# A transformer decoder in two streams: exponentials and values in halves, single projections as steps, expert weights by the piece, a written order of all steps

**Profile.** One profiled execution on the slowest core, in us unless ns is written; L12 is line 12 of the kernel. 1 busy time (PEld: TensorE's weight loads), 2 busy tenths in 40 slices (PEclk: granted clock), 3 DMA queues, 4 the chain that ended last, 5 costly groups with the idle time before them and its releaser, 6 DMA issues.

```text
span 143.5 us, 3978 instructions; the slowest of 8 cores (136.4 to 143.5 us)
## 1 busy us (share of the span) xinstructions
PE 134.5 (94%) x1723; PEld 98.0 (68%) x1723; DVE 60.8 (42%) x177; ACT 41.2 (29%) x115; POOL 23.2 (16%) x62
## 2 busy tenths in 40 slices
PE   6999999997999999899999999999999999999960
PEld 2675787776888999789887588577678546554620
DVE  7034335532103576865686373152142531233122
ACT  4040433136210563854024123313414501100100
POOL 8101001272001341415034011000010100010001
PEclk9999999998555799999999999999999999999999
DMA  3558537544564545562000000000000000000000
GB/s 44 105 112 136 137 61 203 136 102 132 146 195 146 173 143 152 154 151 75 0 5 0 5 0 5 0 5 0 7 0 5 0 0 0 5 18 0 0 0 18
DMA packets 8167, 9.23 MB, mean 64 GB/s; under 512 B 2763, under 2 KB 4310, under 8 KB 8150
## 3 DMA queue, kind: packets, MB, share of 16 engines
q1 hardware_dynamic: 8150, 8.98, 24.5%
HBM read 8.85 MB, written 0.13 MB: 63 GB/s over the span
## 4 chain that ended last, share of the span: by engine, by line
PE 77%; issue 11%; ACT 7%; DVE 3%; POOLq 0%; POOL 0%; DVEq 0%
PE f_ps L563 43%; PE s_ps L563 32%; ACT f_PT L978 3%; ACT s_PT L978 1%; PE f_ps L783 1%; PE f_ps L811 1%; DVE s_pick L1195 0%; POOLq L292 0%; PE s_ps L811 0%; ACT f_V L967 0%; ACT s_Vc L967 0%; POOL f_rstd L1349 0%; PE f_ps L836 0%; DVE s_wsum L1190 0%; DVE s_x L1158 0%
## 5 line engine op out<-in xcount | busy, mean ns | idle before, releaser
L563 PE MATMUL s_ps<-nothing 128*128 128x256 bf16 (+1 forms) x85 | 16.6, 337 | 1.2 <-DVE nothing L1268 1.2
L563 PE MATMUL f_ps<-nothing 128*128 128x256 bf16 x91 | 15.1, 297 | 0.0
L563 PEld LDWEIGHTS s_ps<-nothing 128*128 128x128 bf16 x85 | 9.2, 114 | 5.2 <-issue 2.2
L1349 POOL TENSOR_TENSOR f_rstd<-f_var,neghalf 128x1 f32<-128x1 f32 x6 | 3.3, 551 | 54.0 <-DVE f_var L1153 54.0
L563 PEld LDWEIGHTS f_ps<-nothing 128*128 128x128 bf16 x91 | 9.7, 110 | 1.7
L1349 POOL TENSOR_TENSOR s_rstd<-s_var,neghalf 128x1 f32<-128x1 f32 x6 | 3.3, 548 | 35.2 <-DVE s_var L1153 35.2
L1108 DVE TENSOR_REDUCE s_mx<-s_ps 128x16 f32<-128x1024 f32 x4 | 4.9, 1226 | 8.1 <-PE s_ps L563 8.1
L563 PE MATMUL f_ps<-tw_sb,f_gdiag 128*32 128x512 f32 x64 | 7.5, 597 | 0.0
L563 PE MATMUL s_ps<-tw_sb,s_gdiag 128*32 128x512 f32 x64 | 7.5, 597 | 0.0
L1108 DVE TENSOR_REDUCE f_mx<-f_ps 128x16 f32<-128x1024 f32 x4 | 4.9, 1226 | 5.1 <-PE f_ps L563 5.0
L1265 DVE TENSOR_TENSOR s_mW<-s_ps,base 128x512 f32<-128x512 f32 x4 | 2.8, 691 | 8.3 <-PE s_ps L563 8.3
(11 more groups left out here) (311 smaller groups left out, 269.3 us busy)
## 6 DMA issues: line engine op xcount, KB each, us to landing
tw_sb<-in_ff_tw SPq DMA_DIRECT2D x16, 256.0 KB, 3.3
w_sb<-in_moe_w SPq DMA_DIRECT2D x8, 256.0 KB, 4.4
sq<-in_squares SPq DMA_DIRECT2D x4, 256.0 KB, 3.8
base<-in_ff_w SPq DMA_DIRECT2D x2, 256.0 KB, 2.7
sq<-in_squares SPq DMA_DIRECT2D x2, 128.0 KB, 3.5
mask_i<-in_mask SPq DMA_DIRECT2D x1, 128.0 KB, 4.5
gw_sb<-in_gw2r SPq DMA_DIRECT2D x1, 128.0 KB, 3.6
f_xT<-in_xT SPq DMA_DIRECT2D x1, 64.0 KB, 2.5
```

The lines of the kernel that those rows point to most:

```text
L563: return nc.tensor.matmul(o, lhsT, rhs, start=start, stop=stop, skip_group_check=True)
L1349: tt(s.rstd[:, :], s.var[:, :], neghalf[:, :], ALU.pow).then_inc(s.sem["pw"], 1)
```

**Timings so far.**

- median of 3 runs: 144.46 us
- lowest and highest: 143.25 and 144.52 us
- the profiled execution: 145.26 us
- its span on the slowest core (core 4): 143.5 us
- spans of the 8 cores: 136.4 to 143.5 us
- TensorE (PE) busy: 134.5 us, 94%
- VectorE, ScalarE, GpSimd busy: 60.8, 41.2, 23.2 us
- products with zeros on core 4: 176 (27 of them at the head, until 7.9 us)

**Reference program.**

```python
x = _layernorm(x + self_attention_causal(x))               # a0: softmax(q k / sqrt(8)) v, @ Wo + bo
x = _layernorm(x + cross_attention(x, ctx, mask))          # c0
x = _layernorm(x + experts(x))                             # m0: top 2 of 8, relu(x W1)^2 W2, all 8 computed
x = _layernorm(x + retention(x))                           # r1: rotary q, k; (q k / sqrt(8) * decay) v, gated by silu
x = _layernorm(x + cross_attention(self_attention(x), ctx))# s1, c1
x = _layernorm(x + generated_ffn(x))                       # f1: W1, W2 mixed from 8 templates for each sequence
```

**Modification.**

- The exponential `ex`, the decay product `dm` of the retention and the products with the values `pv` are each two steps of two PSUM banks.
- The projections of the self attentions and of the retention, one step `proj` before, become `projk`, `projq`, `projv` and `gatep`, each with its own waits.
- The expert weights are loaded earlier, and expert i waits only for its own piece (`piece`); the loads ahead of the feed-forward's templates keep about three transfers under way; biases, turn tables and the retention's squares come in another order.
- `planned()`, its margins and `FILL` are gone. `ORDER` lists all steps of both streams as text, and a `+n` puts n products with zeros of 256 columns ahead of a TensorE step: 128 in all. Ahead of everything stand 16 of 512 columns, one in each of the eight banks and eight in the last.
- One of the causal masks (bank 2) moves from the step `mask` to `sc`.

```diff
-LOADS = {"xT": 2600, "a0qk": 4700, "a0vo": 5200, "ctx": 7300, "c0": 9300, "mask": 10000, "bo": 9500, "bias": 11500, "moe_g": 12000,
-         "s1": 14500, "c1": 16500, "turn": 23000, "late": 27000, "moe_1": 28500, "moe_2": 29500, "r1": 31500, "f1": 33000,
-         "gen1": 58000, "gen2": 60000}
+LOADS = {"xT": 3300, "a0qk": 4900, "a0vo": 5500, "ctx": 7500, "c0": 9000, "bo": 9000, "mask": 10300, "moe_g": 11800,
+         "moe_1.0": 11500, "moe_2.0": 13000, "s1": 14000, "moe_1.1": 15500, "moe_2.1": 17000, "c1": 18000, "bias": 18500,
+         "moe_1.2": 20000, "moe_2.2": 21500, "turn": 21500, "r1": 22500, "moe_1.3": 24000, "moe_2.3": 25500, "late": 26500,
+         "f1": 28500, "gen1": 58000, "gen2": 60000}
...
-          (("ex", l, 0), "ACT", 1030, [("sub", l, 0)]),
-          (("pv", l, 0), "PE", 930, [("ex", l, 0), ("ve", l, 0)]),
-          (("rc", l, 0), "DVE", 260, [("pv", l, 0)]),
-          (("y", l, 0), "DVE", 350, [("rc", l, 0)]),
-          (("yt", l, 0), "PE", 220, [("y", l, 0)]),
+          (("sub", l, 0), "PE", 450, [("mte", l, 0)])]
+    for n in range(2):
+        o += [(("ex", l, n), "ACT", 560, [("sub", l, 0)]),
+              (("pv", l, n), "PE", 470, [("ex", l, n), ("ve", l, 0)])]
...
+ORDER = """
+0.a0.projq 0.a0.projk 1.a0.projk 0.a0.projv 1.a0.projv 0.a0.kme 0.a0.qe 0.a0.ve 0.a0.mask 1.a0.projq 1.a0.ve 1.a0.kme 0.a0.sc 0.a0.mx 1.a0.qe 1.a0.xb
+1.a0.mask 1.a0.sc 1.a0.mx 0.a0.mt 0.a0.xb 0.a0.mte 0.a0.sub+4 0.a0.ex 1.a0.mt+2 1.a0.mte 0.a0.ex.1 0.a0.pv+3 1.a0.sub 0.a0.pv.1 0.c0.kv 1.a0.ex
...
+0.c0.xb 1.a0.xt 1.a0.xte 1.c0.projq+4 0.c0.mx 1.c0.qe 0.c0.mt+4 1.c0.xb 1.c0.mask 0.c0.mte 0.c0.sub+4 1.c0.sc 1.c0.mx 0.c0.ex 0.c0.pv 0.c0.ex.1
+0.c0.pv.1 0.c0.rc 0.in.prep1+3 0.c0.y 0.in.small 1.c0.mt 0.c0.res 0.in.sigx 0.c0.yt+1 0.in.sig 1.c0.mte 0.c0.yte 1.c0.sub 0.c0.op 0.c0.ln1 1.c0.ex
...
+1.f1.gc 1.f1.gt 0.f1.add1.1 0.f1.u 1.f1.gd 1.f1.gen1 1.f1.gen1.1 0.f1.gelu 1.f1.add1 1.f1.bias1 0.f1.gen2.1 1.f1.add1.1 0.f1.add2 0.f1.add2.1
+1.f1.gen2 1.f1.u 1.f1.add2 1.f1.gen2.1 0.f1.out 1.f1.res 1.f1.add2.1 0.f1.ln1 1.f1.gelu 1.f1.out 1.f1.ln1 0.f1.pw 1.f1.pw 0.f1.ln2 1.f1.ln2 0.f1.store
+1.f1.store
+"""
+
...
+def sequences():
+
+    engines = {(w,) + key: engine for w in range(STREAMS) for key, engine, *_ in steps_of(w) if key[0] != "load"}
+    order, zeros = {e: [] for e in ENGINES}, {}
+    for token in ORDER.split():
+        token, _, count = token.partition("+")
+        w, l, name, *number = token.split(".")
+        op = int(w), name, l, int(number[0]) if number else 0
+        order[engines.pop(op)].append(op)
+        zeros[op] = int(count or 0)
+    assert not engines
+    return order, zeros
...
-        WARM = 8
-        FILL = 0.7
...
             sp.dma_start(sq[:, 4:8, :], squares[:, 4:8, :]).then_inc(loaded["c0"], 16)
+            sp.dma_start(bo[:, :], rows[0:512].rearrange("(n p) -> p n", p=128), allow_slow_non_contiguous=True).then_inc(loaded["bo"], 16)
             sp.dma_start(mask_i[:, :], mask.rearrange("b k -> (b k)").partition_broadcast(128)).then_inc(loaded["mask"], 16)
             sp.wait_ge(g.loaded["xT"], 16)
-            sp.dma_start(bo[:, :], rows[0:512].rearrange("(n p) -> p n", p=128), allow_slow_non_contiguous=True).then_inc(loaded["bo"], 16)
             sp.dma_start(g.ctxT[:, :], ctxT_d[1]).then_inc(g.loaded["ctx"], 16)
-            sp.dma_start(col[:, :], cols).then_inc(loaded["bias"], 16)
+            sp.wait_ge(f.loaded["ctx"], 16)
+            sp.dma_start(w1_sb[:, 0:2, :], moe_w1[:, 0:2, :]).then_inc(loaded["moe_1"], 16)
+            sp.dma_start(wg_sb[:, :], moe_g).then_inc(loaded["moe_g"], 16)
             sp.wait_ge(loaded["c0"], 16)
-            sp.dma_start(wg_sb[:, :], moe_g).then_inc(loaded["moe_g"], 16)
+            sp.dma_start(w2_sb[:, 0:4, :], moe_w2[:, 0:4, :]).then_inc(loaded["moe_2"], 16)
             sp.wait_ge(loaded["mask"], 16)
             sp.dma_start(sq[:, 12:16, :], squares[:, 12:16, :]).then_inc(loaded["s1"], 16)
-            a, b = c1_at["cos"][0], c1_at["sin"][1]
-            sp.dma_start(trig[:, :, :].rearrange("p a k -> p (a k)"), consts1[:, a:b]).then_inc(loaded["turn"], 16)
-            sp.wait_ge(loaded["moe_g"], 16)
-            sp.dma_start(sq[:, 16:20, :], squares[:, 16:20, :]).then_inc(loaded["c1"], 16)
             for n, b in enumerate(("bv_r", "bv_s", "bv_c", "bg_r")):
                 a = r_at[b][0]
                 row = rows[a:a + D].rearrange("(o n) -> o n", o=1)
...
-            def fill(who, op):
+            def fill(who, count):
                 for other in (1 - who, who):
-                    if held[other]:
+                    if count and held[other]:
                         bank, at = held[other]
-                        for _ in range(int(FILL * min(idle[op], 3000) / 107)):
+                        for _ in range(count):
                             mm(streams[other].ps[:, bank, at:at + 256], nothing[:, 0:128], nothing[:, 0:256], start=False, stop=False)
                         return
...
-                    if idle[who, name, l, i] > 200:
-                        fill(who, (who, name, l, i))
+                    fill(who, zeros.get((who, name, l, i), 0))
...
+                    if name in ("projk", "projq") and l == "r1":
+                        n = 0 if name == "projk" else 1
+                        mm(ps[:, n, 0:GT], W(("r1k", "r1q")[n]), s.xT[:, :], start=True, stop=True)
+                        mm(ps[:, n, GT:2 * GT], wturn[:, 1 - n, :], s.xT[:, :], start=True, stop=True).then_inc(s.sem[name], 1)
+                    elif name == "projk":
+                        mm(ps[:, 1, 256:256 + GT], W(l + "k"), s.xT[:, :], start=True, stop=True).then_inc(s.sem["projk"], 1)
+                    elif name == "projq":
+                        at = ps[:, 0 if l in SELF else 2, 256:256 + GT]
+                        weights, source = (wqo[:, :], s.yT) if l == "c1" else (W(l + "q"), s.xT)
+                        mm(at, weights, source[:, :], start=True, stop=True).then_inc(s.sem["projq"], 1)
+                    elif name == "projv" and l == "r1":
+                        values(s, 2, 0, s.xT, W("r1v"), rowv[:, 0, :]).then_inc(s.sem["projv"], 1)
+                    elif name == "projv":
+                        values(s, 2, 256, s.xT, W(l + "v"), None).then_inc(s.sem["projv"], 1)
+                    elif name == "gatep":
+                        mm(ps[:, 3, 0:D], s.xT[:, :], W("r1g"), start=True, stop=False)
+                        mm(ps[:, 3, 0:D], onesr[:, :], rowv[:, 3, :], start=False, stop=True).then_inc(s.sem["gatep"], 1)
                     elif name == "kv":
...
-                        if due := w.done(s, before, l):
+                        if due := w.done(s, before, l, i):
                             pe.wait_ge(s.sem[before], due.count)
                         if due := w.done(s, "ve", l):
                             pe.wait_ge(s.sem["ve"], due.count)
                         V_ = s.Vc if l in CROSS else s.V
                         wide = 2 * HD if l == "r1" else 2 * HD + 2
-                        for n in range(H // 2):
+                        for n in range(4 * i, 4 * i + 4):
...
-                            if due := w.load("moe_1"):
-                                pe.wait_ge(loaded["moe_1"], due.count)
                         else:
                             if due := w.done(s, "relu", l, i - 2):
                                 pe.wait_ge(s.sem["relu"], due.count)
+                        if due := w.piece("moe_1", i // 2):
+                            pe.wait_ge(loaded["moe_1"], due.count)
...
-            for _ in range(WARM):
+            for s in streams:
+                for n in range(4):
+                    mm(s.ps[:, n, :], nothing[:, 0:128], nothing[:, :], start=True, stop=True)
+            for _ in range(8):
                 mm(streams[1].ps[:, 3, :], nothing[:, 0:128], nothing[:, :], start=True, stop=True)
...
-                        fn(o, ps[:, :, 256:512], ACT.Exp, scale=SCALE).then_inc(s.sem["ex"], 1)
+                        fn(o[:, 2 * i:2 * i + 2], ps[:, 2 * i:2 * i + 2, 256:512], ACT.Exp, scale=SCALE).then_inc(s.sem["ex"], 1)
...
-                        banks = lambda a: a[:, :, :, :].rearrange("p (g n) b q -> p g (n b q)", n=2)
-                        tt(banks(s.PT), ps[:, :, 256:512], banks(DT), ALU.mult).then_inc(s.sem["dm"], 1)
+                        banks = lambda a: a[:, 4 * i:4 * i + 4, :, :].rearrange("p (g n) b q -> p g (n b q)", n=2)
+                        tt(banks(s.PT), ps[:, 2 * i:2 * i + 2, 256:512], banks(DT), ALU.mult).then_inc(s.sem["dm"], 1)
```

More of the change, by code:

```diff
@@ L72, in attention @@
     if l in SELF:
[L73 to L77, removed]
-    else:
-        o += [(("projq", l, 0), "PE", 220, [x, w] + ([("prep3e", "in", 0)] if l == "c1" else [])),
-              (("qe", l, 0), "ACT", 280, [("projq", l, 0)])]
+        free = [("kme", "c1", 0), ("ve", "c1", 0)] if l == "s1" else []
@@ new lines, in attention @@
+        o += [(("projk", l, 0), "PE", 215, [x, w] + free),
```

(112 more changed lines are left out.)

148 lines of the change are left out of this document (69 added, 79 removed).

**Forecast.** TensorE was taken to carry most of the chain, with its clock the largest single loss. 144.5 - 6.5 (clock) - 1.5 (halved exponentials) - 0.5 (small waits) = 136.0 us, range 131.5 to 142.5.

**Effect.** New time over old: 0.919, so faster.

| | before | after |
|---|---|---|
| median | 144.46 us | 132.14 us |
| lowest to highest of 4 runs | 143.25 to 144.52 us | 131.31 to 133.01 us |
| the profiled execution, and its span on the slowest core | 145.26, 143.5 us | 133.01, 131.2 us |
| spans of the 8 cores | 136.4 to 143.5 us | 128.4 to 131.2 us |
| zero products between the steps (beside those at the head) | 149 | 125 in the trace (128 in the text) |

The time after is 0.919 of the time before, with an interval of 0.903 to 0.934. Such a ratio leaves out executions in which one half of the chip's cores lagged behind the other at a lower granted clock, or which took over 1.5% longer than the fastest. Both profiled executions are 1.8 us longer than the span of their slowest core.

A forecast was written before the change was run, and what follows sets the result against it.

The forecast's parts named there:

- The clock would give 6.5 us, as no core would fall any more: First cross attention: closing TensorE's gap keeps every core's clock up, likeliest at somewhat better than even odds; minus 6.5 us.
- A gap in TensorE's work makes the clock fall: Core 4, first cross attention: a 1.03 us exponential leaves TensorE nothing to do; half clock for 13.5 us costs about 6.7.
- Halved exponentials and tighter single steps give 1.5 and 0.5 us: Exponentials on the chain, 6.2 us: halving nets 1.5 us; single projections and written order trim TensorE's small waits, 0.5 us.
- Halving helps by itself: Exponentials on the chain: halving removes at most 3.1 of 6.2 us, second starts give some back; 1.5 us counted.
- The head stays as it is: Kernel start: 16 products of 512 columns take at half clock about what the old 27 took; no change.
- Earlier expert weights free nothing: Expert weight loads: loading earlier gains nothing, as the chain holds no load.
- The strongest way to a slower kernel: two falls, 147 us: Two clock falls at other places: 142.5 plus about 6 us, less other gaps' returns, about 147 us; slower had chance 0.07.

**Why the prediction came near, and which steps of it were wrong.**

The time was forecast at 136.0 us, in 131.5 to 142.5, and came at 132.14 us. The direction was right and the size too small: 8.5 us forecast, 12.3 us measured. The main cause is the written order of the steps of the two streams. With the old planner back and everything else of the change kept, the kernel takes 143.54 us. A core that keeps its clock then needs 134.3 us from the first projection on, instead of 122.3 us with the written order and 129.8 us before the change. This stretch, from the first projection to the end, is called the body here. That the forecast came near is partly luck: it gave the clock too much and the shorter body far too little.

1. *The clock would give 6.5 us, as no core would fall any more.* The place was right, the size not quite. In the profiled executions the falls cost the slowest core 5.74 us before and 1.58 us after, which is 4.2 us. The forecast took half of the fall's length, 6.7 us, and checked it by the distance of 7.0 us between two cores. But 1.3 us of this distance lie at the head, where one core starts its first projection at 7.94 us and the other at 6.69. And a fall of 13.7 us cost less than half its length, probably because 5.1 us of it were padding. In two of the four runs after no core fell, and they took 131.3 us; in the others a short fall was left, and they took 133.0 us. Two moves in the old order, which put the exponential of the first cross attention under the scores of the other stream, saved 4.5 us by themselves (139.99 us), though the body became 0.6 us longer.
2. *A gap in TensorE's work makes the clock fall.* Only partly. That the two moves against the gap took the long falls away speaks for it. But before the change seven of the eight cores stood idle for the same 0.86 us in this place, and three of them fell while four did not; the eighth, which fell too, stood idle for less at a time (0.26 and 0.38 us). Nor was TensorE without work during that exponential, as the forecast has it: on the slowest core two turning products ran, 0.49 us. After the change three cores fell to 0.50 at 34.0 us though TensorE was busy for all of the 4 us before, in part with narrow products (18 columns in the values, one in the preparations); the other five ran the same products and didn't fall. That fall takes 3.4 us instead of 13.7. What picks the cores and sets the length of a fall stays open. The Trainium skill, "TensorE: Matmul & The Clock Gate", in the table of "Why this matters for your kernels", traces drops in mid-kernel to idle gaps of TensorE; by that rule these three cores would not fall, their traces disagree, and the traces decide.
3. *Halved exponentials and tighter single steps give 1.5 and 0.5 us.* This is the term that was mis-sized: instead of 2.0 us, the body of a core that keeps its clock is 7.5 us shorter. It was priced by the exponentials on the chain, 6.2 us, of which at most half could go. But the chain counts as TensorE's work the products with a tile of zeros that pad its waits. Before, they filled 22.4 us of the body (149 of them), and TensorE stood idle for another 8.3 us. After, it is 20.3 us (125) and 4.3 us. The same useful products took 1.4 us less as well, 97.7 instead of 99.1 us. So 4.0 of the 7.5 us are idle time, 2.1 us padding and 1.4 us the products themselves. With the planner back, padding and idle time were 31.4 and 5.2 us, and by the times of the signals in the trace all but about 3 us of that padding stood where TensorE had to wait anyway. This wait for other engines is the slack that the better order closes.
4. *Halving helps by itself.* It doesn't. With the exponential, the decay product and the products with the values halved in the kernel before, and the order left to its planner, the kernel took 148.11 us, 3.6 us more, though it had only short falls: the body was 8.4 us longer, with 227 zero products between the steps, and the second stream came 16 us later to its first cross attention. Under the written order the halves are worth 1.9 us of body. With whole exponentials there, the kernel takes 141.01 us, and its slowest core falls to half clock from 18 to 28 us and from 93 to 103 us. What the halves do can be read on ScalarE in the first attention. The maxima of the other stream pass between the two halves, at 14.77 us; behind a whole exponential they start at 15.34 us, and TensorE waits 0.89 us for them. Halves also leave banks of PSUM free: an exponential over two banks lets TensorE write the values of the same stream into another bank, at 14.93 us, while the second half runs from 14.93 to 15.53 us. The Trainium skill, "PSUM — Partial Sum Buffer", section "PSUM bank collisions raise a hardware error", says that two engines may not touch one bank at a time in the same 32 partitions, even at different columns; no run here shows a collision.
5. *The head stays as it is.* Right: the first projection of the slowest core moved from 7.94 to 7.36 us, within what cores differ by among themselves.
6. *Earlier expert weights free nothing.* Right under the written order: with the old loads and waits the changed kernel takes 133.02 us, and its profiled cores end at the same 128.5 and 131.2 us. One of the four runs took 148.68 us, and the reason isn't known.
7. *The strongest way to a slower kernel: two falls, 147 us.* It didn't come with this change, but it is what the zero products hold off. Without the 128 between the steps the kernel takes 157.75 us (median; 149.21 to 161.67), with TensorE at half clock for 95 us in two falls on the slowest core.

The share of the single projections wasn't measured by itself. Whole exponentials with single projections and the written order have a body of 124.2 us, so order and projections together are worth 5.6 of the 7.5 us. Nor was the number of zero products changed apart from the order, other than to none.

**What to carry to other kernels.**

A busy share of 94% says little where a kernel pads its waits: count the padding and the idle time first (here 149 products with zeros, 22.4 us, and 8.3 us idle), as the waits under them are the slack that a better order of two interleaved streams can claim. In this kernel splitting a step gave nothing until the order used the halves, and its planner made a worse order from the finer step list; so change both together, and measure a core that kept its clock apart from the slowest one. Where the slowest of eight cores counts, a stretch in which the clock falls on one core costs as much as one in which it falls on all.

**What the runs showed of the hardware.**

- Falls of TensorE's clock are a matter of single cores with the same program: before, the profiled cores 0, 2, 4 and 5 stood at 0.952 and the others at 0.992 or above; after, cores 1, 3 and 5 at 0.981 and the others at 0.995 or above.
- The same wait doesn't decide it. Before, TensorE stood idle for 0.86 us somewhere between 31 and 33.4 us on cores 0 to 3 and 5 to 7, and cores 0, 2 and 5 fell about 1 us later. With whole exponentials under the written order it waited 0.89 us in the first attention on cores that fell at 18 us (core 4) and on cores that didn't (0, 2, 5 and 7).
- A fall also came with TensorE busy throughout, in a stretch with narrow products (cores 1, 3 and 5 after, at 34.0 us). In the profiled executions with padding between the steps the falls lasted 3.4, 6.8, 10.2 or 13.7 us; without it they were up to 61 us long.
- The granted clock in the records reads 1.00 at the head, where products of 512 columns first start 0.43 us apart, which is 1.2 GHz, and later 0.22 us apart. The moment when a core leaves the slow pace differs: the same head ended at 6.09 us on core 6 and at 7.60 us on core 4 of the changed kernel, and core 4's span is longer by the same 1.5 us. The Trainium skill, "TensorE: Matmul & The Clock Gate", section "What's actually happening", says that the number of slow products at the start varies from run to run. The trace bears this out from core to core of one execution: 7 of the 16 started at the slow pace on core 6, 14 on core 4.
